# Value pairs of a windowed attention filled inside SBUF instead of through DRAM

## Chip, cores and metric

The kernel runs on 8 cores of one Trainium2 chip. Each core works on one batch row; nothing passes between the cores. The metric is the device time of the slowest core, in microseconds.

## The reference, cut to what matters

A first block (linear attention and a mixture of eight experts) and a sparse attention come before; they are not touched. What follows is a stack of six layers, each a windowed attention and a feed-forward part. Per batch row there are 256 tokens of width 128, 16 heads of width 64, and windows of 32 tokens:

```python
def look(t):                      # each window sees the window before it and itself
    p = jnp.pad(t, ((0, 0), (0, 0), (1, 0), (0, 0), (0, 0)))
    return jnp.concatenate([p[:, :, :nw], p[:, :, 1:]], axis=3)
bk2, bv2 = (look(bk), look(bv))
...
sim = jnp.einsum('bhwie,bhwje->bhwij', bq, bk2) * QK_SCALE
attn = jax.nn.softmax(jnp.where(mask, -jnp.finfo(sim.dtype).max, sim), -1)
out = jnp.einsum('bhwij,bhwje->bhwie', attn, bv2)
...
for i in range(DEPTH):            # DEPTH = 6
    x = attn_layer(shift_tokens(x), Wqkv[i], qs[i], ksc[i], Wo[i]) + x
    x = ffn_layer(shift_tokens(x), ln_g[i], ln_b[i], W1[i], b1[i], W2[i], b2[i]) + x
```

The concatenation `bv2` is what the change is about: window g needs the 32 value rows of window g-1 (the lower half) and its own 32 rows (the upper half), 64 rows of 64 columns per head.

## The kernel before, in words

The stack is cut into 12 units, two per layer: unit v = 2l + c handles layer l and the token half c (128 tokens, four windows). Each engine has a program of its own. Within a program the steps of neighbouring units are interleaved by hand-written slot tables (`PE_AT`, `ACT_AT`, `DVE_AT`, `POOL_AT`, `SP_AT`): unit v starts at slot `STARTS[v]`, 86 slots after the one before, and a step is emitted at the start slot plus its number in the table. So an engine's order is fixed, and one late step holds whatever stands behind it on the engine.

The path of the values in a unit: PE multiplies (`values`, the lines L706, L707 and L710 shared with the q and k products) into a bank of PSUM; ACT copies the two halves of 512 columns into `vn` (`evacuate_v`, L1060), which has one token per partition. SP stores each half to `v_rows` in DRAM (`store_values`, L1750) and, when both stores of the unit have landed, loads them back into `v2` (`pair_values`, L1766). There, partitions 64r to 64r+31 hold the window before and 64r+32 to 64r+63 the own window, for the column half r; the four windows g lie side by side along the free axis. Four loads fill a `v2`, the two of `lower = 0` (window before) and the two of `lower = 1` (own window). There are two buffers of `v2`, one for each c. Then PE's `attend` (L780) of the first half of the heads waits for all four loads and for the transposed probabilities `pT` (ACT, L1085).

SP issues everything in order, and its order per layer is: stores and loads of the unit c = 0; the first store of c = 1; its second store; then `load_rest` of the next layer (`w_rest`: the weights `wo`, `w1` and three pieces of `w2`, L1693, L1695, L1697; in layers 1 to 4); then the loads of the pairs of c = 1; then `load_projections` (`w_proj`: L1682, L1686) of the layer after the next, once the split of the weights before it is done.

Of the kernel before, what the change touches and what calls it, by code (L numbers as in the profile page):

```python
# [7 lines left out]
F32 = mybir.dt.float32  # L8
# [4 lines left out]
ACT = mybir.ActivationFunctionType  # L13
# [4 lines left out]
P = 128  # L18
D = 128
S = 256  # L20
TC = S // P
# [16 lines left out]
DEPTH, HEADS, DH, WIN = 6, 16, 64, 32  # L38
INNER = HEADS * DH
# [5 lines left out]
NW = P // WIN  # L45
# [118 lines left out]
class Slots:  # L164
# [5 lines left out]
    def to(self, step):  # L170
        while self.now < self.at[step]:
# [23 lines left out]
               z_out=226))  # L195
POOL_AT = (dict(cos0=0, cos1=0, add0=0, add1=0, cos2=0, add2=6, cos3=18, add3=23, lo0=71, lo1=74, lo2=75),
           dict(cos0=0, cos1=0, add0=0, add1=0, cos2=0, add2=8, cos3=14, add3=17, lo0=35, lo1=37, lo2=43))
SP_AT = (dict(st0=0, st1=18, pair0=33, pair1=69, w_proj=116, w_rest=139, out=278),
         dict(st0=1, st1=29, pair0=53, pair1=67, w_proj=76, w_rest=178, out=210))


SIGNALS = (
# [8 lines left out]
    "pe_s smax exp pe_pT pT pe_o att pe_oT oT pe_wo z_mid ln_xc ln_sq ln_var ln_sd hn pe_w1 gelu hh pe_w2 z_out "  # L211
    "final pe_out out_rows own_dve own_act "
    "ld_ident ld_x ld_first ld_rows ld_wmod0 ld_wmod0r ld_wmod1 ld_qkv0 ld_w0 ld_rf ld_const ld_gain ld_gate ld_in0 ld_in1 ld_out0 ld_out1 "
    "ld_proj ld_rest0 ld_rest1 v2_0 v2_1 st_v0 st_v1 st_out").split()

N_W0 = 5
N_PROJ = 3
# [5 lines left out]
PAIR_DMAS = 4  # L223
# [4 lines left out]
class Kernel:  # L228
# [47 lines left out]
    def ring(self, name, n, shape, dt=F32):  # L276
        return [self.sb(f"{name}{k}", shape, dt) for k in range(n)]
# [64 lines left out]
    def stack_buffers(self):  # L342

        ring = self.ring
        self.raw, self.rt, self.t2 = (self.sb(n, [P, 2 * INNER]) for n in ("raw", "rt", "t2"))
        self.sq_r = ring("sq", 2, [P, INNER])
        self.rn_r = ring("rn", 2, [P, 2 * HEADS])
        self.qT_r = ring("qT", 2, [P, HP, P])
        self.kT = ring("kT", 2, [P, HP, WIN + S])
        self.p_r = ring("p", 2, [P, HP, 2, 2 * WIN])  # L350
        self.sm_r = ring("sm", 2, [P, 4, HEADS])
        self.vn = self.sb("vn", [P, INNER])
        self.v2_r = ring("v2", 2, [P, NW, HP * DH])
        self.pT = self.sb("pT", [P, HP, P])
        self.oT = self.sb("oT", [P, INNER // P, P])
        self.lnf = ring("lnf", 2, [P, 2, P])
        self.hn = ring("hn", 2, [P, P])
        self.hh = ring("hh", 2, [P, NJ, P])
        self.o_rows = self.sb("o_rows", [P, TC, D])
        self.v_rows = self.nc.dram_tensor("v_rows", (2, S, 2, INNER // 2), F32).ap()  # L360

    def share(self, early, late):
        with ExitStack() as self.early:
# [58 lines left out]

def pair_count(v):

    return 16 * PAIR_DMAS * (v // 2 + 1)


def pe_program(k):
# [263 lines left out]
    def unit(v):  # L692
# [76 lines left out]
        def attend(h):  # L769
            pair = k.pair[h]  # L770
            if v == 0:
                pe.wait_ge(s["zero_kv"], ZEROS)
            if h == 0:
                pe.wait_ge(s[f"v2_{c}"], pair_count(v))
            pe.wait_ge(s["pT"], 2 * v + h + 1)
            for i in range(HP // 2):
                hp, at = h * HP // 2 + i, 256 + i * DH
                for g in range(NW):
                    for r, rows in enumerate(halves):
                        e = pe.matmul(pair[WIN * g:WIN * (g + 1), r, at:at + DH],  # L780
                                      k.pT[rows, hp, WIN * g:WIN * (g + 1)],
                                      k.v2_r[c][rows, g, hp * DH:(hp + 1) * DH], start=True, stop=True)
            e.then_inc(s["pe_o"], 1)
# [142 lines left out]
def act_program(k):  # L926
    act, s = k.nc.scalar, k.s
# [100 lines left out]
    def unit(v):  # L1028
        l, c = divmod(v, TC)
# [25 lines left out]
        def evacuate_v(r):  # L1055
            j = 2 * v + r
            act.wait_ge(s["pe_v"], j + 1)
            if r == 0 and v:
                act.wait_ge(s[f"st_v{1 - c}"], 32 * ((v + 1) // 2))
            act.activation(k.vn[:, r * 512:(r + 1) * 512], k.one.at["v", j][:, :], ACT.Copy).then_inc(s["vn"], 1)  # L1060

        def evacuate_qk(n):
            src, h = four(k.one.at["qkT", QK_EVACS * v + n]), n // 2
# [63 lines left out]
        t = Slots(ACT_AT[c])  # L1127
# [5 lines left out]
        square(0)  # L1133
        yield from t.to("v0")
        evacuate_v(0)
        yield from t.to("raw2")
        raw(2)
# [5 lines left out]
        square(1)  # L1143
        yield from t.to("v1")
        evacuate_v(1)
        yield from t.to("norm1")
        norm(1)
# [526 lines left out]
def sp_program(k):  # L1674
    sp, s, a = k.nc.sync, k.s, k.a

    def load_projections(l):
        w, raw = a["L1_ffn_Wqkv"][l], k.w_raw
        if l:

            sp.wait_ge(s["w_lo"], NCHUNK * l)
        sp.dma_start(raw[:, 0:4, :].rearrange("p n e -> p (n e)"), w[:, 0:2 * INNER]).then_inc(s["ld_proj"], 16)  # L1682

        src = w[:, 2 * INNER:].rearrange("d (hp r e) -> d r hp e", r=2, e=DH)
        for r in range(2):
            sp.dma_start(raw[:, 4 + r, :].rearrange("d (hp e) -> d hp e", e=DH), src[:, r, :, :])\  # L1686
                .then_inc(s["ld_proj"], 16)

    def load_rest(l):
        par = l % 2  # L1690
        if l >= 2:
            sp.wait_ge(s["pe_w2"], TC * (l - 1))
        sp.dma_start(k.wo[par][:, :, :], a["L1_ffn_Wo"][l].rearrange("(m p) n -> p m n", p=P))\  # L1693
            .then_inc(s[f"ld_rest{par}"], 16)
        sp.dma_start(k.w1[par][:, :], a["L1_ffn_W1"][l]).then_inc(s[f"ld_rest{par}"], 16)  # L1695
        for j, (at, n) in enumerate(DIC):
            sp.dma_start(k.w2[par][0:n, j, :], a["L1_ffn_W2"][l][at:at + n, :]).then_inc(s[f"ld_rest{par}"], 16)  # L1697
# [43 lines left out]
    def unit(v):  # L1741
        l, c = divmod(v, TC)

        def store_values(r):
            if c == 0 and r == 0 and l >= 2:

                for n in range(TC):
                    sp.wait_ge(s[f"v2_{n}"], 16 * PAIR_DMAS * (l - 1))
            sp.wait_ge(s["vn"], 2 * v + r + 1)
            sp.dma_start(k.v_rows[l % 2, c * P:(c + 1) * P, r, :], k.vn[:, r * 512:(r + 1) * 512])\  # L1750
                .then_inc(s[f"st_v{c}"], 16)

        def pair_values(lower):

            if lower == 0:
                sp.wait_ge(s[f"st_v{c}"], 32 * (l + 1))
                if v >= 2:
                    sp.wait_ge(s["pe_o"], 2 * (v - 1))
                elif v == 0:
                    sp.wait_ge(s["zero_kv"], ZEROS)  # L1760
            g0 = 1 if c == 0 and lower == 0 else 0
            first = (NW * c + g0 - 1 + lower) * WIN
            for r in range(2):
                at = 2 * WIN * r + WIN * lower
                src = k.v_rows[l % 2, first:first + (NW - g0) * WIN, r, :].rearrange("(g j) e -> j g e", j=WIN)
                sp.dma_start(k.v2_r[c][at:at + WIN, g0:, :], src).then_inc(s[f"v2_{c}"], 16)  # L1766

        t = Slots(SP_AT[c])
        yield from t.to("st0")
        store_values(0)  # L1770
        yield from t.to("st1")
        store_values(1)
        yield from t.to("pair0")
        pair_values(0)
        yield from t.to("pair1")
        pair_values(1)
        yield from t.to("w_proj")
        if c == 1 and l < DEPTH - 2:
            load_projections(l + 2)
        yield from t.to("w_rest")  # L1780
        if c == 0 and 1 <= l < DEPTH - 1:
            load_rest(l + 1)
        yield from t.to("out")
        if l == DEPTH - 1:
            sp.wait_ge(s["out_rows"], c + 1)
            sp.dma_start(k.out[c * P:(c + 1) * P, :], k.o_rows[:, c, :]).then_inc(s["st_out"], 16)

    interleave([(STARTS[v], unit(v)) for v in range(NU)])
    sp.wait_ge(s["st_out"], 16 * TC)

# [74 lines left out]
```

## Time and profile before

| what | us |
|---|---|
| median of 3 runs | 344.65 (341.69 to 344.69) |
| profiled execution | 341.23 |
| its span on the slowest core (core 3) | 339.9 |
| spans of the eight cores | 328.3 to 339.9 |
| PE, DVE, ACT, POOL busy, share of core 3's span | 90, 71, 71, 58 % |

The time is that of the slowest core, so a span of another core tells what the same program takes when less goes against it. A busy share is a mean over the whole span; the first 80 us belong to the blocks that are not touched.

### The profile page before, as it was taken

The page shows a single profiled execution, that of the slowest core. Times are in us where ns is not written, and L with a number is a line of the kernel's source. Part 1 is how long each engine was busy: PE and PEld are TensorE (multiplying, and loading weights), DVE is VectorE, ACT ScalarE, POOL GpSimd, SP SyncE. Part 2 cuts the span into 40 slices and gives each one's busy share as a digit, 9 for nine tenths or more (in the row PEclk, how much of TensorE's full clock was granted, in tenths as well). Part 3 has the DMA queues.
Part 4 walks back from the last instruction along what each step waited for, and adds up shares of the span by engine and source line. Part 5 has one row for each costly group of instructions (what it writes and reads, how often), then busy time and mean ns, then how long its engine had stood idle before and what let it go on. Part 6 is the DMA issues. An engine that isn't in the chain of part 4 may idle for free.

```text
span 339.9 us, 11623 instructions; the slowest of 8 cores (328.3 to 339.9 us)
## 1 busy us (share of the span) xinstructions
PE 304.6 (90%) x4789; PEld 247.1 (73%) x4789; DVE 241.1 (71%) x496; ACT 240.5 (71%) x472; POOL 198.0 (58%) x189
## 2 busy tenths in 40 slices
PE   8998999889689898997899988998999997999896
PEld 8767899778567767675676766777777765777695
DVE  1636411467679798888688889698978986888823
ACT  3215456426458987989589888998989895888725
POOL 1239132104979597695766949597785957539000
PEclk9969989999999999999799999999999997999999
DMA  5889940410501565038750468408771291412400
GB/s 107 229 186 298 265 125 1 153 34 23 144 7 65 125 191 169 34 104 190 206 140 33 129 155 251 111 36 207 204 201 31 84 210 51 117 27 80 111 2 15
DMA packets 37793, 41.22 MB, mean 121 GB/s; under 512 B 14873, under 2 KB 24942, under 8 KB 36974
## 3 DMA queue, kind: packets, MB, share of 16 engines
q1 hardware_dynamic: 37732, 40.49, 44.8%
q8 instruction: 38, 0.62, 0.8%
q14 instruction: 13, 0.11, 0.1%
q10 hardware_dynamic: 10, 0.00, 0.0%
HBM read 34.06 MB, written 6.42 MB: 119 GB/s over the span
## 4 chain that ended last, share of the span: by engine, by line
PE 52%; ACT 11%; DMA 11%; DVE 9%; issue 7%; SPq 6%; POOL 4%; POOLq 0%; DVEq 0%
DMA v<-v_rows 9%; PE pair L780 6%; PE bank L706 5%; PE bank L707 4%; PE bank L710 4%; PE bank L811 4%; PE bank L766 3%; PE bank L789 3%; PE pair L606 3%; PE bank L595 3%; SPq L1697 2%; PE pair L820 2%; PE pair L595 2%; PE bank L732 2%; PE bank L606 2%
## 5 line engine op out<-in xcount | busy, mean ns | idle before, releaser
L1626 POOL TENSOR_TENSOR rt<-raw,rot 128x512 f32<-128x512 f32 x48 | 67.3, 1407 | 36.6 <-ACT raw L1039 36.3
L1608 POOL TENSOR_TENSOR w_lo<-w_raw,w_hi 128x512 fp32r<-128x512 f32 x36 | 46.7, 1299 | 58.4 <-ACT w_hi L951 58.4
L1638 POOL TENSOR_TENSOR rt<-rt,t 128x512 f32<-128x512 f32 x48 | 69.1, 1450 | 2.0
L1438 DVE SCALAR_TENSOR_TENSOR rt<-rn,rt 128x512 f32<-128x512 f32 x48 | 43.9, 916 | 4.5 <-POOL rt L1638 4.2
L1424 DVE TENSOR_TENSOR t<-bank,rot 128x512 f32<-128x512 f32 x48 | 32.7, 685 | 4.7 <-ACT raw L1039 3.9
L1039 ACT ACTIVATE raw<-bank 128x512 f32<-128x512 f32 x48 | 28.6, 598 | 10.0 <-PE bank L710 9.0
L706 PE MATMUL bank<-w_hi,x_parts 128*128 128x512 f32 x72 | 33.6, 467 | 0.9 <-DVE x_parts L1244 0.8
L732 PE MATMUL bank<-const,rt 128*128 128x128 f32 x192 | 28.9, 278 | 3.8 <-DVE rt L1438 3.8
L780 PEld LDWEIGHTS pair<-v,pT 64*32 64x32 f32 x1536 | 16.9, 106 | 17.0 <-issue 9.7
L710 PE MATMUL bank<-w_hi,x_parts 128*128 128x512 f32 x72 | 29.2, 406 | 0.0
L707 PE MATMUL bank<-w_lo,x_parts 128*128 128x512 f32 x72 | 29.2, 405 | 0.0
L1431 DVE TENSOR_REDUCE rn<-sq 128x16 f32<-128x1024 f32 x24 | 29.0, 1208 | 0.2 <-ACT sq L1046 0.2
L780 PE MATMUL pair<-v,pT 64*32 64x64 f32 x1536 | 21.3, 226 | 7.6 <-DMA v<-v_rows 4.5
L811 PE MATMUL bank<-oT,wo 128*128 128x128 f32 x192 | 24.6, 280 | 1.8 <-ACT oT L1092 1.7
L732 PEld LDWEIGHTS bank<-const,rt 128*128 128x128 f32 x192 | 21.4, 141 | 6.0 <-issue 4.4
L811 PEld LDWEIGHTS bank<-oT,wo 128*128 128x128 f32 x192 | 22.5, 191 | 4.3 <-issue 2.5
L1046 ACT ACTIVATE sq<-raw 128x1024 f32<-128x1024 f32 x24 | 25.2, 1051 | 0.4
L951 ACT ACTIVATE w_hi<-w_raw 128x512 fp32r<-128x512 f32 x36 | 22.4, 622 | 0.2
L798 PE MATMUL bank<-hn,w 128*128 128x128 f32 (+1 forms) x144 | 21.2, 285 | 0.7
L757 PE MATMUL pair<-kT,qT 64*32 64x64 f32 x1536 | 20.8, 224 | 0.9 <-ACT kT L1073 0.5
L798 PEld LDWEIGHTS bank<-hn,w 128*128 128x128 f32 (+1 forms) x144 | 17.0, 178 | 4.9 <-issue 2.0
L934 ACT ACT_TABLE_LOAD x14 | 18.0, 1283 | 2.9 <-issue 2.7
(235 smaller groups left out, 671.5 us busy)
## 6 DMA issues: line engine op xcount, KB each, us to landing
v<-v_rows SPq DMA_DIRECT2D x36, 256.0 KB, 5.4
w_raw<-in_L_ffn_Wqkv_dram SPq DMA_DIRECT2D x6, 1024.0 KB, 6.6
v_rows<-vn SPq DMA_DIRECT2D x24, 256.0 KB, 2.3
w_raw<-in_L_ffn_Wqkv_dram SPq DMA_DIRECT2D x12, 256.0 KB, 7.5
wo<-in_L_ffn_Wo_dram SPq DMA_DIRECT2D x6, 512.0 KB
v<-v_rows SPq DMA_DIRECT2D x12, 192.0 KB, 3.2
w_in<-in_L_ffn_W_in_dram SPq DMA_DIRECT2D x2, 1024.0 KB, 11.5
w<-in_L_ffn_W_dram SPq DMA_DIRECT2D x6, 341.0 KB
```

Source lines behind the costliest of these rows:

```text
L706: pe.matmul(bank[:, :], x_hi, w_hi, start=True, stop=False)
L707: pe.matmul(bank[:, :], x_hi, w_lo, start=False, stop=False)
L710: return pe.matmul(bank[:, :], x_lo, w_hi, start=False, stop=True)
L732: e = pe.transpose(tok(bank, i), tok(k.rt, 4 * n + i), k.ident)
L780: e = pe.matmul(pair[WIN * g:WIN * (g + 1), r, at:at + DH], k.pT[rows, hp, WIN * g:WIN * (g + 1)], k.v2_r[c][rows, g, hp * DH:(hp + 1) * D ...
L798: e = pe.matmul(bank[0:n, h * P:(h + 1) * P], k.w1[par][:, h * DI + at:h * DI + at + n], k.hn[c][:, :], start=True, stop=True)
L811: e = pe.matmul(bank[:, 0:P], k.wo[par][:, n, :], k.oT[:, n, :], start=(n == 0), stop=(n == INNER // P - 1))
L1424: dve.tensor_tensor(pairs(k.t2[:, chunk(n)]), pairs(raw)[:, :, ::-1, :], sinv, ALU.mult).then_inc(s["rot_sin"], 1)
L1438: dve.scalar_tensor_tensor(out=x, in0=rn, scalar=MOST, in1=x, op0=ALU.min, op1=ALU.mult)\
L1608: pool.tensor_tensor(k.w_lo[l % 2][:, i, :], k.w_raw[:, i, :], k.w_hi[l % 2][:, i, :], ALU.subtract)\
L1626: pool.tensor_tensor(heads(k.rt[:, chunk(n)]), heads(k.raw[:, chunk(n)]), cosv, ALU.mult)\
L1638: pool.tensor_tensor(k.rt[:, chunk(n)], k.rt[:, chunk(n)], k.t2[:, chunk(n)], ALU.add)\
```

## The change

The DRAM tensor `v_rows` and both stores are gone. `vn` becomes a ring of two, one for each token half. SP fills `v2` from `vn` itself, window by window and column half by column half: 16 transfers per unit (14 for c = 0, whose first window has none before it), each 32 partitions of 2 KB, which is 64 KB. The window before the first one of c = 1 comes from the other buffer, the last window of c = 0. ACT's copy into a `vn` now waits for the pair transfers that read this buffer; SP's wait ahead of the pairs is for the second copy into `vn`, no longer for the stores to land. The slots of the two stores disappear from SP's table, the other slots stay.

```diff
-SP_AT = (dict(st0=0, st1=18, pair0=33, pair1=69, w_proj=116, w_rest=139, out=278),
-         dict(st0=1, st1=29, pair0=53, pair1=67, w_proj=76, w_rest=178, out=210))
+SP_AT = (dict(pair0=33, pair1=69, w_proj=116, w_rest=139, out=278),
+         dict(pair0=53, pair1=67, w_proj=76, w_rest=178, out=210))
...
-        self.vn = self.sb("vn", [P, INNER])
+        self.vn = self.ring("vn", 2, [P, INNER])
...
-        self.v_rows = self.nc.dram_tensor("v_rows", (2, S, 2, INNER // 2), F32).ap()
...
 def pair_count(v):
 
-    return 16 * PAIR_DMAS * (v // 2 + 1)
+    l, c = divmod(v, TC)
+    return 16 * ((l + 1) * 4 * NW - (0 if c else 2 * (l + 1)))
...
         def evacuate_v(r):
             j = 2 * v + r
             act.wait_ge(s["pe_v"], j + 1)
-            if r == 0 and v:
-                act.wait_ge(s[f"st_v{1 - c}"], 32 * ((v + 1) // 2))
-            act.activation(k.vn[:, r * 512:(r + 1) * 512], k.one.at["v", j][:, :], ACT.Copy).then_inc(s["vn"], 1)
+            if r == 0 and v >= 2:
+                act.wait_ge(s[f"v2_{c}"], pair_count(v - 2))
+                if c == 0:
+                    act.wait_ge(s["v2_1"], pair_count(v - 1))
+            act.activation(k.vn[c][:, r * 512:(r + 1) * 512], k.one.at["v", j][:, :], ACT.Copy).then_inc(s["vn"], 1)
...
-        def store_values(r):
-            if c == 0 and r == 0 and l >= 2:
-
-                for n in range(TC):
-                    sp.wait_ge(s[f"v2_{n}"], 16 * PAIR_DMAS * (l - 1))
-            sp.wait_ge(s["vn"], 2 * v + r + 1)
-            sp.dma_start(k.v_rows[l % 2, c * P:(c + 1) * P, r, :], k.vn[:, r * 512:(r + 1) * 512])\
-                .then_inc(s[f"st_v{c}"], 16)
-
         def pair_values(lower):
 
             if lower == 0:
-                sp.wait_ge(s[f"st_v{c}"], 32 * (l + 1))
+                sp.wait_ge(s["vn"], 2 * v + 2)
                 if v >= 2:
                     sp.wait_ge(s["pe_o"], 2 * (v - 1))
                 elif v == 0:
                     sp.wait_ge(s["zero_kv"], ZEROS)
-            g0 = 1 if c == 0 and lower == 0 else 0
-            first = (NW * c + g0 - 1 + lower) * WIN
-            for r in range(2):
-                at = 2 * WIN * r + WIN * lower
-                src = k.v_rows[l % 2, first:first + (NW - g0) * WIN, r, :].rearrange("(g j) e -> j g e", j=WIN)
-                sp.dma_start(k.v2_r[c][at:at + WIN, g0:, :], src).then_inc(s[f"v2_{c}"], 16)
+            for g in range(NW):
+                if lower:
+                    own, at = c, g
+                elif g:
+                    own, at = c, g - 1
+                elif c:
+                    own, at = c - 1, NW - 1
+                else:
+                    continue
+                src = k.vn[own][at * WIN:(at + 1) * WIN, :]
+                for r in range(2):
+                    to = 2 * WIN * r + WIN * lower
+                    sp.dma_start(k.v2_r[c][to:to + WIN, g, :], src[:, r * 512:(r + 1) * 512]).then_inc(s[f"v2_{c}"], 16)
...
-        yield from t.to("st0")
-        store_values(0)
-        yield from t.to("st1")
-        store_values(1)
```

## Rows read from the trace of the kernel before

**Rows 1.** Spans of four of the eight cores, with mean granted clock.

```profile
core 1: 330.6 us, clock 0.982
...
core 3: 339.9 us, clock 0.977
...
core 6: 333.2 us, clock 0.980
core 7: 338.6 us, clock 0.985
```

**Rows 2.** Chain that ended last, core 3, by line.

```profile
DMA v<-v_rows 9%; PE pair L780 6%; PE bank L706 5%; PE bank L707 4%; PE bank L710 4%; PE bank L811 4%; PE bank L766 3%; PE bank L789 3%; PE pair L606 3%; PE bank L595 3%; SPq L1697 2%; PE pair L820 2%; PE pair L595 2%; PE bank L732 2%; PE bank L606 2%
```

**Rows 3.** Waits of `attend`, core 3, then core 1: total us, times, longest.

```profile
PE pair L780 <- DMA v<-v_rows: 4.5, 3, 2.4
...
PE pair L780 <- DMA v<-v_rows: 0.5, 1, 0.5
```

**Rows 4.** Timeline, PE, core 3: first `attend` of units 0, 3, 4, 11.

```profile
101.44 0.86 PE L780 MATMUL pair<-v,pT 64*32 64x64 f32 x64
...
161.18 0.77 PE L780 MATMUL pair<-v,pT 64*32 64x64 f32 x55 [1.71 <-DMA v<-v_rows]
...
183.48 0.86 PE L780 MATMUL pair<-v,pT 64*32 64x64 f32 x64
...
321.17 0.85 PE L780 MATMUL pair<-v,pT 64*32 64x64 f32 x64 [0.78 <-ACT pT L1085]
```

**Rows 5.** Stretch, core 3: its length, busy engines, granted clock, DMA share, GB/s.

```profile
164.00:167.00 3.00, 3.00 (x8) 2.01 (x7) 1.15 (x2) 1.39 (x3) 0.71 (x2) 0.51 1.20 285
```

**Rows 6.** Timeline, PE: `attend` of units 0 and 11 on core 1, core 7.

```profile
101.69 0.86 PE L780 MATMUL pair<-v,pT 64*32 64x64 f32 x64
...
311.85 0.91 PE L780 MATMUL pair<-v,pT 64*32 64x64 f32 x64 [0.78 <-ACT pT L1085]
...
103.56 0.86 PE L780 MATMUL pair<-v,pT 64*32 64x64 f32 x64
...
319.79 0.95 PE L780 MATMUL pair<-v,pT 64*32 64x64 f32 x64 [0.78 <-ACT pT L1085]
```

**Rows 7.** Timeline, ACT, core 3: second value copy of units 3, 4, 5, 11.

```profile
147.15 0.59 ACT L1060 ACTIVATE vn<-bank 128x512 f32<-128x512 f32 x1
...
170.33 0.61 ACT L1060 ACTIVATE vn<-bank 128x512 f32<-128x512 f32 x1
...
189.75 0.59 ACT L1060 ACTIVATE vn<-bank 128x512 f32<-128x512 f32 x1
...
309.91 0.59 ACT L1060 ACTIVATE vn<-bank 128x512 f32<-128x512 f32 x1
```

**Rows 8.** Timeline, SP's issues, core 3, behind unit 3's second store.

```profile
148.15 0.43 SPq L1693 DMA_DIRECT2D wo<-in_L_ffn_Wo_dram  x1
...
149.34 2.89 SPq L1697 DMA_DIRECT2D w<-in_L_ffn_W_dram  x3
152.34 2.83 SPq L1766 DMA_DIRECT2D v<-v_rows  x4
```

**Rows 9.** Landing of a unit's four pair loads: unit 3, then unit 4.

```profile
DMA to landing us min/median/max: 5.6/6.5/7.5
...
DMA to landing us min/median/max: 2.8/4.1/5.2
```

**Rows 10.** The 24 stores: issue ns min/median/max, then landing.

```profile
L1750 SPq DMA_DIRECT2D v_rows<-vn x24: 332/338/3630, 83.6 to 310.5; - x24
...
DMA to landing us min/median/max: 2.0/2.3/6.7
```

**Rows 11.** Issues of 64 KB loads at the start (first, third), then landing.

```profile
L1704 SPq DMA_DIRECT2D w_q<-in_L_attn_Wq_dram x1: 432/432/432, 2.2 to 2.2; - x1
...
L1704 SPq DMA_DIRECT2D w_v<-in_L_attn_Wv_dram x1: 429/429/429, 3.1 to 3.1; - x1
...
DMA to landing us min/median/max: 2.9/2.9/3.1
```

More of the change, by code:

```diff
@@ L213 @@
     "ld_ident ld_x ld_first ld_rows ld_wmod0 ld_wmod0r ld_wmod1 ld_qkv0 ld_w0 ld_rf ld_const ld_gain ld_gate ld_in0 ld_in1 ld_out0 ld_out1 "
-    "ld_proj ld_rest0 ld_rest1 v2_0 v2_1 st_v0 st_v1 st_out").split()
+    "ld_proj ld_rest0 ld_rest1 v2_0 v2_1 st_out").split()
 N_W0 = 5
```

## Prediction

> **What bounds the kernel now.** I read the spans of the cores first [rows 1]. The same program takes 330.6 us on core 1 and 339.9 us on core 3; the time is that of the slowest core, so the question is what makes the slow cores slow. The chain that ended last on core 3 [rows 2] names the loads of the value pairs as its largest single entry, 9% of the span. That share is an upper bound at most: where another path is nearly as late, a step on the chain can vanish and give back little. What was lost is better read from the waits [rows 3]: PE's `attend` stood still for the pair loads for 4.5 us on core 3 and for 0.5 us on core 1.
>
> The wait costs more than its length. From the first `attend` of unit 0 to that of unit 11, core 3 takes 321.17 - 101.44 = 219.7 us [rows 4], core 1 takes 311.85 - 101.69 = 210.2 us and core 7 319.79 - 103.56 = 216.2 us [rows 6]. What lies outside this stretch is 120.2 us on core 3, 120.4 on core 1 and 122.4 on core 7 (span less stretch). So the whole excess of core 3 over core 1, 9.5 us, arises among these units. It is twice the 4.5 us of waiting. One reason can be seen: behind the wait of 1.71 us at 161.18 [rows 4] the granted clock of PE is 0.51 in the stretch 164 to 167 [rows 5], that is the lower of its two levels (1.2 instead of 2.4 GHz), while PE is busy all the time; its products there take twice as long until the clock is back.
>
> Why the pairs are late is seen in unit 3 (c = 1). The second value copy ends at 147.15 + 0.59 = 147.74 [rows 7]. SP then issues the store and, ahead of the pair loads, the five weight loads of `w_rest`, from 148.15 to 149.34 + 2.89 = 152.23 [rows 8]. The pair loads follow at 152.34 and share the DMA engines with those weights: they land 5.6 to 7.5 us after issue, while in unit 4 (c = 0), which has no weights ahead of it, it is 2.8 to 5.2 us [rows 9]. PE would have begun `attend` at 161.18 - 1.71 = 159.47.
>
> **The change part by part.** I call the end of the second value copy T, and the time from T to where PE is ready for `attend` the budget. For c = 1 it is 159.47 - 147.74 = 11.7 us (unit 3), and for the last unit 321.17 - (309.91 + 0.59) = 10.7 us; for c = 0 it is 183.48 - (170.33 + 0.61) = 12.5 us (unit 4) [rows 4, 7].
>
> *Removed: the stores and the way through DRAM.* Two issues of 0.34 us a unit, and 2.3 us to landing [rows 10], which lie between T and the pair loads. All of it is on the way T to `attend`.
>
> *Moved: `w_rest`.* With the stores gone, nothing of c = 1 stands ahead of it on SP. It is issued behind the pairs of c = 0, as soon as the unit before has finished its feed-forward (its wait on `pe_w2`). In layer 2 T of c = 0 is 170.94; its transfers are issued by about 178 (next paragraph), and T of c = 1 is 189.75 + 0.59 = 190.34 [rows 7]. The issues of these five loads took 4.1 us [rows 8], so they end near 182, 8 us ahead of the next pairs, and only a load that is still under way after that could touch them: I take nothing. If that cover goes (the wait on `pe_w2` ends late), the price is again the up to 4.1 us of issue ahead of the pairs. `w_proj` keeps its place behind the pairs of c = 1; it is now issued after 16 transfers instead of four, but it waits for the weight split in any case.
>
> *Added: 16 issues (14 for c = 0) and SBUF to SBUF transfers.* The trace has no transfer from SBUF to SBUF and no burst of 16, so I bound it. An issue: 0.34 us for the stores, whose shape is nearest (two dimensions, rows of 2 KB) [rows 10]; 0.45 us from one 64 KB load to the next at the start, (3.1 - 2.2) / 2 [rows 11]; at worst 2.89 / 3 = 0.96 us, of three loads issued into a full queue [rows 8]. I take 0.43, the duration of an issue in rows 11, near the upper of the two close rows. Landing: 2.0 to 2.3 us (stores, read from `vn`) up to 3.1 us (64 KB loads) [rows 10, 11]; I take 2.5. With the last issue starting 15 x 0.43 = 6.5 us after T, the pairs are complete at T + 9.0 us for c = 1, and at 13 x 0.43 + 2.5 = T + 8.1 us for c = 0. The bounds are 15 x 0.34 + 2.0 = 7.1 and 15 x 0.96 + 3.1 = 17.5 us. Do the transfers queue behind each other? The three 64 KB loads of rows 11 were issued 0.45 us apart and landed 2.9, 2.9 and 3.1 us after issue, so hardly; and four loads with the same bytes as a unit's pairs landed within 5.2 us of their issue [rows 9], so the bytes move faster than 16 issues are given out. The issue train sets the end, and 9.0 us is below each budget: 2.7 us are left for c = 1, 1.7 for the last unit, 4.4 for c = 0. What is late next is PE itself.
>
> The Trainium skill speaks against this change: DMA: Bandwidth & Descriptors, Rules for kernel authors, says that many small transfers are to be coalesced, and that under 64 KB one pays mostly overhead. If that overhead were paid one transfer after the other, the pairs would come far behind the budget (last rival); by rows 11 it is paid side by side.
>
> *Added: ACT's wait for the pairs that read the buffer.* The copy of unit v (c = 0) waits for the pairs of unit v - 1. On PE the product that it copies stands behind `attend` of v - 1, which waits for the same transfers; so the wait has ended when ACT comes to it. Queued behind it are the q and k copies of the unit; price nothing, by order on PE and not by a time. Without this order it would be the lateness of the pairs once more.
>
> *Sum.* Every core then runs the stretch as core 1 does, less its own 0.5 us of waiting: 210.2 - 0.5 = 209.7 us. Core 3: 120.2 + 209.7 = 329.9; core 7: 122.4 + 209.7 = 332.1, the slowest. Core 6 had 333.2 us [rows 1], and small stalls of other causes will stay on some core; I add 1 us. Span 333.1, plus 1.3 us around it (341.23 - 339.9): 334.4 us. The profiled execution before lay 3.4 us below the median of the runs; the lateness of loads from DRAM is a likely part of that scatter, so I forecast 334.5 us for the runs too, 2.9% below the median of 344.65.
>
> **The rivals.**
> 1. *The wait goes but the slowest core stays slow.* Half of core 3's excess is clock and follow-up stalls, which I put down to the pairs. If other waits (weights arriving late, for one) cause them, only the pure waiting of 4.5 us goes on core 3, and core 7 keeps 338.6: about 338 to 340 of span, 339.5 to 341 us. For it: cores differ by more than their waits. Against: core 1 has the same program and work without the excess. Chance 0.14.
> 2. *Slower: the issue train is longer than the budget.* Place: SP, between T and `attend`, in each unit. With p per issue and 2.5 us to landing, c = 1 has a stall of 15p + 2.5 - 11.7. It begins at p = 0.61; six units of it eat up the 9.5 us gained at 15p + 2.5 - 11.7 = 1.6, p = 0.72; beyond, it is slower. At p = 0.96 a unit c = 1 loses 15 x 0.96 + 2.5 - 11.7 = 5.2 us and c = 0 loses 13 x 0.96 + 2.5 - 12.5 = 2.5 us, together 6 x 5.2 + 5 x 2.5 = 44 us, 378 us in all, and more by the lower clock behind each stall. For it: the issues in rows 8. Against: those were issued while two larger loads were under way; here nothing else is in the queue at T. Chance 0.08.
> 3. *Transfers one at a time.* If each ends before the next begins, at 2.0 us [rows 10], a c = 1 unit takes 32 us, c = 0 28 us: 6 x 20.3 + 5 x 15.5 = 199 us more, above 530. Rows 11 speak against it. Chance 0.02. (It is what the rule of the Trainium skill quoted above would come to at its worst.)
>
> **How the numbers follow.** The forecast has 0.76: 329 us (all cores near core 1, quick start) to 338 us (two more microseconds of stalls, runs above profile). The range 329 to 342 takes in rival 1; the 0.10 of rivals 2 and 3 and some of the tails stay out. About 1% is what a measurement of this kernel can tell from no change: 341.2 us and below is faster. Rival 1 lies on that border, I split it: faster 0.78, same 0.12, slower 0.10.
>
> **What would show it.** Right: no or hardly any wait of `attend` for transfers into `v` on all cores; SP's 16 issues in 5.5 to 7 us directly behind the second value copy; `w_rest` issued ahead of that copy; spans of all cores within 4 us, at 329 to 333. Wrong: issues of more than 0.6 us, landings above 5 us, `attend` waiting in units of both halves, or spans above 338 without a wait for the pairs. The forecast fails first if SBUF to SBUF transfers of 32 partitions land much later than the rows here suggest.

## Result and profile after

The changed kernel takes 350.65 us (median of 10 runs, 347.73 to 353.31), the kernel before on the same chip 341.83 (10 runs, 338.25 to 344.69). The ratio is 1.0247 [1.0198, 1.0296]: 2.5% slower, where 334.5 us and a gain had been forecast. A repetition on another chip (below) gave 1.0353 [1.0263, 1.0442]. Times are medians of all runs where no single one is named, while the ratios, and the median spans of cores given below, leave out executions and cores in which a die shows a lower granted clock.

The profiled execution took 350.88 us. Spans of the cores (rows 1 of before):

```profile
core 1: 338.0 us, clock 0.976
...
core 3: 333.0 us, clock 0.991
...
core 6: 349.6 us, clock 0.976
```

The chain that ended last, slowest core 6, by engine and then by line (beside [rows 2]):

```profile
PE 42%; SPq 21%; DVE 10%; ACT 8%; DMA 8%; issue 7%; POOL 3%; POOLq 0%; DVEq 0%
SPq L1766 20%; DMA v<-vn 6%; PE pair L780 6%; PE bank L706 4%; PE bank L710 3%; PE bank L707 3%; PE pair L606 3%; PE bank L766 3%; PE bank L789 3%; PE pair L820 2%; PE bank L595 2%; DMA rf_rows<-in_L_attn_rw_dram 2%; POOL rt L1628 2%; PE bank L606 2%; DVE rn L1433 1%
```

In [rows 2] the largest entry was the landing of the pairs (DMA, 9%). Now the landing has 6%, and SP's queue, giving out the transfers, has 20%. The waits of `attend` (total us, times, longest), core 6 and then core 3:

```profile
PE pair L780 <- DMA v<-vn: 14.9, 7, 3.4
...
PE pair L780 <- DMA v<-vn: 5.7, 6, 1.7
```

They are 5.7 us on the best core and 14.9 on the worst, against 0.5 and 4.5 in [rows 3]. The other cores lie between. The timeline of PE, core 6: first `attend` of unit 0 and of units 1, 3, 4, 5, 7, 9, 11.

```profile
103.38 0.86 PE L780 MATMUL pair<-v,pT 64*32 64x64 f32 x64
...
125.06 1.18 PE L780 MATMUL pair<-v,pT 64*32 64x64 f32 x64 [3.36 <-DMA v<-vn]
...
166.99 0.86 PE L780 MATMUL pair<-v,pT 64*32 64x64 f32 x64 [2.34 <-DMA v<-vn]
...
187.17 0.86 PE L780 MATMUL pair<-v,pT 64*32 64x64 f32 x64 [0.31 <-DMA v<-vn]
...
208.51 0.86 PE L780 MATMUL pair<-v,pT 64*32 64x64 f32 x64 [3.15 <-DMA v<-vn]
...
249.52 0.86 PE L780 MATMUL pair<-v,pT 64*32 64x64 f32 x64 [1.56 <-DMA v<-vn]
...
289.31 0.86 PE L780 MATMUL pair<-v,pT 64*32 64x64 f32 x64 [1.54 <-DMA v<-vn]
...
328.18 0.86 PE L780 MATMUL pair<-v,pT 64*32 64x64 f32 x64 [2.60 <-DMA v<-vn]
```

All six units of the second half (c = 1) wait, 1.5 to 3.4 us each; of the units c = 0 only unit 4 waits, 0.31 us. The stretch from unit 0 to unit 11 is 328.18 - 103.38 = 224.8 us, 15.1 us above the forecast 209.7, and the waits are 14.9 us. On all eight cores the stretch less these waits is 209.2 to 211.2 us, so here the loss is the waiting itself. The clock adds nothing behind unit 3's wait, unlike [rows 5]: it is 1.00 in that stretch (same columns as there):

```profile
166.00:169.00 3.00, 2.01 (x72) 1.79 (x73) 2.42 (x5) 1.21 (x2) 3.00 (x3) 1.00 0.84 243
```

What SP did, core 6: its timeline around units 2 and 3, then the pair transfers of units 1, 3, 5, 7, 9 and 11 from the view of one tile (issue in ns, min/median/max; first and last start).

```profile
133.63 9.77 SPq L1766 DMA_DIRECT2D v<-vn  x14
143.45 0.59 SPq L1695 DMA_DIRECT2D wo<-in_L_ffn_Wo_dram  x1
...
144.74 1.28 SPq L1699 DMA_DIRECT2D w<-in_L_ffn_W_dram  x3
153.04 12.49 SPq L1766 DMA_DIRECT2D v<-vn  x16
165.57 0.58 SPq L1684 DMA_DIRECT2D w_raw<-in_L_ffn_Wqkv_dram  x1
```

```profile
L1766 SPq DMA_DIRECT2D v<-vn x16: 507/592/1950, 110.1 to 121.5; - x16
...
L1766 SPq DMA_DIRECT2D v<-vn x16: 518/591/1968, 153.0 to 164.9; - x16
...
DMA to landing us min/median/max: 1.9/2.0/3.4
...
L1766 SPq DMA_DIRECT2D v<-vn x16: 513/591/1662, 193.7 to 204.2; - x16
...
DMA to landing us min/median/max: 1.9/2.0/4.3
...
L1766 SPq DMA_DIRECT2D v<-vn x16: 513/591/1377, 236.4 to 246.5; - x16
...
L1766 SPq DMA_DIRECT2D v<-vn x16: 513/591/1752, 276.2 to 287.3; - x16
...
L1766 SPq DMA_DIRECT2D v<-vn x16: 507/591/1602, 315.7 to 326.2; - x16
```

`w_rest` is out before the second half's values exist, as forecast (L1695 to L1699 at 143.45 to 146.02). In unit 3 the second value copy ends at 152.42 + 0.59 = 153.01, T (second row below). The sixteenth issue starts at T + 11.9, and PE, ready at 166.99 - 2.34 = T + 11.6, gets the pairs at T + 14.0. An issue takes 0.59 us, 0.63 from start to start, and one or two in each of these trains are held, that is, take 1.1 to 2.0 us. ACT's copies hold up nothing: in units 1 to 5 the only idle time ahead of one is the 0.60 us for PE in the first row (timeline of ACT, core 6).

```profile
128.52 0.60 ACT L1062 ACTIVATE vn<-bank 128x512 f32<-128x512 f32 x1 [0.60 <-PE bank L710]
...
152.42 0.59 ACT L1062 ACTIVATE vn<-bank 128x512 f32<-128x512 f32 x1
```

### The profile page after: what moved, and what is told of

Its sections match the earlier page's. It is cut to its first block, busy times and chain, and to the rows that moved or that the text cites. A ratio compares the mean times of both kernels' runs of the same rounds, so it can differ in the third digit from the quotient of the medians.

```text
span 349.6 us, 11726 instructions; the slowest of 8 cores (333.0 to 349.6 us)
## 1 busy us (share of the span) xinstructions
PE 303.5 (87%) x4789; PEld 247.9 (71%) x4789; DVE 245.2 (70%) x496; ACT 240.7 (69%) x472; POOL 198.4 (57%) x189
## 4 chain that ended last, share of the span: by engine, by line
PE 42%; SPq 21%; DVE 10%; ACT 8%; DMA 8%; issue 7%; POOL 3%; POOLq 0%; DVEq 0%
SPq L1766 20%; DMA v<-vn 6%; PE pair L780 6%; PE bank L706 4%; PE bank L710 3%; PE bank L707 3%; PE pair L606 3%; PE bank L766 3%; PE bank L789 3%; PE pair L820 2%; PE bank L595 2%; DMA rf_rows<-in_L_attn_rw_dram 2%; POOL rt L1628 2%; PE bank L606 2%; DVE rn L1433 1%
## 5 line engine op out<-in xcount | busy, mean ns | idle before, releaser
L1610 POOL TENSOR_TENSOR w_lo<-w_raw,w_hi 128x512 fp32r<-128x512 f32 x36 | 48.6, 1350 | 61.0 <-ACT w_hi L951 61.0
L1640 POOL TENSOR_TENSOR rt<-rt,t 128x512 f32<-128x512 f32 x48 | 67.7, 1422 | 2.0
L780 PE MATMUL pair<-v,pT 64*32 64x64 f32 x1536 | 21.5, 231 | 16.7 <-DMA v<-vn 14.9
L706 PE MATMUL bank<-w_hi,x_parts 128*128 128x512 f32 x72 | 32.6, 453 | 0.8 <-DVE x_parts L1246 0.6
L710 PE MATMUL bank<-w_hi,x_parts 128*128 128x512 f32 x72 | 28.6, 398 | 0.0
L707 PE MATMUL bank<-w_lo,x_parts 128*128 128x512 f32 x72 | 28.4, 395 | 0.0
L1087 ACT ACTIVATE pT<-bank 128x512 f32<-128x512 f32 x24 | 14.3, 596 | 14.9 <-PE bank L766 14.9
L1464 DVE TENSOR_TENSOR p<-pair,sm 128x512 f32<-128x512 f32 x24 | 16.5, 686 | 8.1 <-PE pair L780 7.8
## 6 DMA issues: line engine op xcount, KB each, us to landing
w_in<-in_L_ffn_W_in_dram SPq DMA_DIRECT2D x2, 1024.0 KB, 11.1
```

The lines of the kernel that those rows point to most:

```text
L706: pe.matmul(bank[:, :], x_hi, w_hi, start=True, stop=False)
L707: pe.matmul(bank[:, :], x_hi, w_lo, start=False, stop=False)
L710: return pe.matmul(bank[:, :], x_lo, w_hi, start=False, stop=True)
L780: e = pe.matmul(pair[WIN * g:WIN * (g + 1), r, at:at + DH], k.pT[rows, hp, WIN * g:WIN * (g + 1)], k.v2_r[c][rows, g, hp * DH:(hp + 1) * D ...
L1610: pool.tensor_tensor(k.w_lo[l % 2][:, i, :], k.w_raw[:, i, :], k.w_hi[l % 2][:, i, :], ALU.subtract)\
L1640: pool.tensor_tensor(k.rt[:, chunk(n)], k.rt[:, chunk(n)], k.t2[:, chunk(n)], ALU.add)\
```

## Experiments

The theory after the result: *a transfer from SBUF to SBUF costs SP 0.6 us and more to issue, and the train of 16 is longer than the budget between T and `attend`.* Rivals: the bytes or the landings are slow; the weights at their new place delay the pairs; the way inside SBUF is slow in itself.

### What an issue costs

**e4_alone.** To the kernel before, at the end, bursts of transfers are added on SP, each burst waited for; only their issue times matter.

```diff
+    def sbuf_32(n):
+        burst([(v2[0][to:to + WIN, g, 0:n], vn[WIN * g:WIN * (g + 1), 0:n]) for to, g in here])
+
+    sbuf_32(512)
+    burst([(v2[0][to:to + WIN, g, :], d) for (to, g), d in zip(here, in_dram)])
+    burst([(d, vn[WIN * g:WIN * (g + 1), 0:512]) for (to, g), d in zip(here, in_dram)])
+    sbuf_32(128)
+    burst([(v2[m][to:to + WIN, 0:2, :].rearrange("p g e -> p (g e)"), vn[0:WIN, :])
+           for m in range(2) for to in (0, 2 * WIN, WIN, 3 * WIN)])
+    burst([(v2[m][:, g, :], vn[:, 0:512]) for m in range(2) for g in range(NW)])
+    burst([(v2[m][:, g, :], rows[0, 0:P, 0, :]) for m in range(2) for g in range(NW)])
```

> The kernel before, and behind its end bursts of transfers on an otherwise idle core, each burst waited for: 12 SBUF to SBUF of 32 x 2 KB, 12 DRAM to SBUF of the same shape, 12 SBUF to DRAM of it, 12 SBUF to SBUF of 32 x 512 B, 8 SBUF to SBUF of 32 x 4 KB, 8 SBUF to SBUF of 128 x 2 KB, 8 DRAM to SBUF of 128 x 2 KB, then 4 single ones. Only the issue and landing times are of interest, not the total. Theory (issue cost is SP's and belongs to the kind SBUF to SBUF): 0.59 us for all SBUF to SBUF bursts whatever their bytes, 0.34 to 0.43 for the ones with DRAM on one side. Rival (bytes or partitions): 32 x 512 B much shorter than 32 x 4 KB, or all bursts of 32 partitions alike whichever memory.

One tile's transfers, core 2: SBUF to SBUF 64 KB, DRAM to SBUF 64 KB, SBUF to DRAM 64 KB, then SBUF to SBUF of 16, 128 and 256 KB, then DRAM to SBUF of 256 KB.

```profile
L1800 SPq DMA_DIRECT2D v<-vn x12: 590/590/660, 350.9 to 358.0; - x12
...
L1800 SPq DMA_DIRECT2D v<-v_rows x12: 351/421/423, 360.0 to 365.0; - x12
...
L1800 SPq DMA_DIRECT2D v_rows<-vn x12: 302/422/485, 367.2 to 372.5; - x12
...
L1800 SPq DMA_DIRECT2D v<-vn x12: 519/590/592, 374.2 to 381.1; - x12
...
L1800 SPq DMA_DIRECT2D v<-vn x8: 507/592/594, 382.9 to 387.3; - x8
...
L1800 SPq DMA_DIRECT2D v<-vn x8: 534/608/614, 389.7 to 394.2; - x8
...
L1800 SPq DMA_DIRECT2D v<-v_rows x8: 348/432/612, 396.9 to 400.2; - x8
```

From start to start (last less first, over count less one): 7.1 / 11 = 0.65 us from SBUF to SBUF, 5.0 / 11 = 0.45 from DRAM, 5.3 / 11 = 0.48 into DRAM. With 512 B instead of 2 KB a row it is 6.9 / 11 = 0.63, with 128 KB 0.63, with 256 KB on 128 partitions 0.64. So the price belongs to an issue with SBUF on both sides, from 16 to 256 KB, and it is there with nothing else under way. With DRAM on one side an issue takes 0.42 us (64 KB), near the 0.43 that the forecast took.

**e6_two_queues.** To the kernel before, at the end: eight transfers from SP alone, then eight from SP while ACT's queue gives out eight others.

```diff
+    act.wait_ge(s["alone"], 128)
+    for dst, src in moves(k, 1):
+        act.dma_start(dst, src).then_inc(s["alone_act"], 16)
```

> The kernel before, and behind its end 8 transfers SBUF to SBUF of 32 x 2 KB from SP alone, then 8 more from SP with 8 from ACT's queue at the same time. Only the issue times are of interest. If the cost sits in each issuing engine, both keep 0.63 us from issue to issue; if it sits in something that both share, the two together get on at 0.63 us, so 1.2 us each.

```profile
L1801 SPq DMA_DIRECT2D v<-vn x8: 574/576/654, 338.2 to 342.6; - x8
L1804 SPq DMA_DIRECT2D v<-vn x8: 508/576/577, 344.6 to 348.8; - x8
L1201 ACTq DMA_DIRECT2D v<-vn x8: 597/598/662, 344.6 to 349.1; - x8
```

One tile's transfers, core 5: both trains run side by side, each at its own pitch (0.60 and 0.64 us), and land within 2.0 to 2.3 us. The cost sits in the issuing engine, not in something that the two share. The Trainium skill (DMA: Bandwidth & Descriptors, Rules for kernel authors) says that spreading transfers over issuing engines saves issue time and nothing else. e6 agrees on the issue time; whether anything else is saved no run here tests. In this kernel issue time is what is short.

### Whether the end of the train decides

**e3_half_as_many.** Eight transfers of 32 rows of 4 KB in place of 16 of 2 KB: the same bytes, half the issues. The kernel leaves out that each window needs its own values: the second half of each row it moves is not the one that the attention needs. Its output differs from the reference's, and it stands for its time alone.

```diff
-            for g in range(NW):
...
+            for first in (0, 2):
+                some = slice(1 if first == c == lower == 0 else first, first + 2)
...
+                src = k.vn[own][at * WIN:(at + 1) * WIN, 0:(some.stop - some.start) * 512]
```

> The changed kernel with half as many transfers of twice the size: 8 per unit, 32 partitions of 4 KB (the first for c = 0 of 2 KB), same bytes in all, same place and wait. The second half of each row is not the one that the attention needs, so the values under the attention differ from the reference's. Theory (each issue costs SP the same, whatever its bytes): 8 issues at 0.63 us, pairs complete at T + 7 us, no wait, ratio 0.97 to 0.985. Rival (the 0.63 us is the bytes' own time, so SP is held by transfers that drain slowly): issues of 1.2 us, train as long as before, ratio 1.02.

Page of e3, issues (KB each, us to landing):

```profile
v<-vn SPq DMA_DIRECT2D x84, 128.0 KB, 2.4
...
v<-vn SPq DMA_DIRECT2D x12, 64.0 KB, 2.0
```

The profiled run took 336.71 us, another one 337.64, against 341.60 for the one run of the kernel before that can be set beside them. The spans of the profiled run are 326.5 to 335.4 us. `attend` waits nowhere for the pairs, and the stretch is 209.4 to 209.9 us on all eight cores. With the bytes unchanged the waits are gone, so bytes and landings were not the cause.

**e2_half_by_half, e7_half_by_half_again, e10_half_by_half_third.** All 16 transfers, unchanged in size; the eight of the first column half are issued behind the first value copy, the eight of the second behind the second. One kernel, three chips.

```diff
-        def pair_values(lower):
-            if lower == 0:
-                sp.wait_ge(s["vn"], 2 * v + 2)
+        def pair_values(r):
+            sp.wait_ge(s["vn"], 2 * v + r + 1)
+            if r == 0:
...
+            for lower in range(2):
+                to = 2 * WIN * r + WIN * lower
+                for g in range(NW):
```

> The changed kernel with the same 16 transfers in another order: the 8 (7) that need only the first half of the value columns are issued behind the first value copy, some 5 us earlier, the other 8 (7) behind the second. Theory (the train of issues, 0.63 us each, is what is late): only 8 issues are left behind T, pairs complete at T + 8 x 0.63 + 2.0 = T + 7.1 us, under the budget of 11.7 us, no wait for v, ratio 0.97 to 0.985 against the kernel before. Rival (the transfers themselves are slow, or the moved weights hurt): the last landings stay 12 us behind T and the time stays near that of the changed kernel, 1.02.

> The same kernel as the half-by-half one before, on record again for a time with an interval. Its trace had no wait of attend for transfers on any core. Theory: the time of a kernel without these waits, 334 to 338 us, ratio 0.97 to 0.985. Rival (waits gone, but something else is as late): ratio 0.99 to 1.0.

> The half-by-half kernel once more on another chip, for a time beside the kernel before. Theory (no waits for the pairs left, all else as before): ratio 0.975 to 0.99, cores at 327 to 336 us where the clock is undisturbed. Rival: 0.99 to 1.01.

The first two give no ratio. e2 has one time beside it, 338.1 us; the median span of the cores is 331.2 us against 333.8 before (e2) and 330.6 against 333.9 (e7). The third gave 336.67 us (334.38 to 337.65), 0.9855 [0.9792, 0.9917] of the kernel before: faster than both kernels. On no core of the three profiled runs do the products of `attend` wait for the pairs; its weight loads wait once, 0.4 us on one core of e7. Of e10, slowest core 4: SP's train of unit 3, the chain by engine, and `attend` of units 0 and 11.

```profile
144.71 10.97 SPq L1766 DMA_DIRECT2D v<-vn  x16
```

```profile
PE 51%; DVE 17%; ACT 14%; issue 8%; POOL 4%; DMA 4%; SPq 1%; POOLq 0%; DVEq 0%; ACTq 0%
```

```profile
104.02 0.86 PE L780 MATMUL pair<-v,pT 64*32 64x64 f32 x64
...
314.35 0.85 PE L780 MATMUL pair<-v,pT 64*32 64x64 f32 x64 [0.78 <-ACT pT L1087]
```

SP is as busy issuing as in the changed kernel, and single issues are still held (one of 1.5 us in this train), but the train begins 4.9 us ahead of T (149.61 here) and ends at T + 6.1. SP's share of the chain falls from 21% to 1%. The stretch is 314.35 - 104.02 = 210.3 us, and 209.4 to 211.2 over the eight cores, against the 209.7 that the forecast had.

### What the moved weights do

**e9_weights_back.** The changed kernel with `w_rest` where it was, between T and the pairs of c = 1.

```diff
+                if c == 1 and 1 <= l < DEPTH - 1:
+                    load_rest(l + 1)
...
-        if c == 0 and 1 <= l < DEPTH - 1:
-            load_rest(l + 1)
```

> The changed kernel with one part undone: in layers 1 to 4 the five weight loads are issued again between the second value copy of c = 1 and its pairs, as in the kernel before. Theory (what counts on the way from T to attend is what SP has to issue in between): 3.5 to 4.5 us more of waiting in each of the four units, plus the lower clock behind, so 16 to 22 us more than the changed kernel, ratio 1.07 to 1.09 against the kernel before. The move of the weights was then a gain inside the change that the train of issues ate up. Rival (the weights' place does not matter): as the changed kernel, 1.02 to 1.035.

366.59 us, 1.0686 [1.0548, 1.0824] of the kernel before. `attend` waits 16.0 to 24.1 us per core. The move is a gain inside the change, 3 to 4% by this ratio and the two of the changed kernel (1.0247 and 1.0353, on other chips); without it the loss would have been near 7%.

**e5_weights_first, e11_weights_first_again.** The kernel before, way through DRAM and all; only the weights are issued earlier, ahead of the second half's stores. (`w_proj` has no work in this table; its slot moves so that it no longer holds back `w_rest`.)

```diff
-SP_AT = (dict(st0=0, st1=18, pair0=33, pair1=69, w_proj=116, w_rest=139, out=278),
+SP_AT = (dict(st0=0, st1=18, pair0=33, pair1=69, w_proj=75, w_rest=80, out=278),
```

> The kernel before with two slots changed (w_proj 75 and w_rest 80 in the table of c = 0, where w_proj has no work), so that the five weight loads now really stand ahead of the stores of c = 1 on SP; the way through DRAM stays. Theory (in the kernel before the pairs of c = 1 were late because the weights stood between the values and them): landings of the pairs as in c = 0 in all units, 2.8 to 5.3 us, hardly a wait of attend, spans of 328 to 334 us, ratio 0.97 to 0.985. Rival (the spread of the cores has another cause): waits gone, spans still up to 340, ratio 0.99 to 1.0.

> The kernel before with the five weight loads ahead of the stores of c = 1, once more, for a time beside the kernel before. Its trace had no wait of attend for the pairs on any core. Theory (the gain lies in the order on SP, not in the way through DRAM): the same ratio as half by half, 0.98 to 0.99. Rival (staying inside SBUF is worth something by itself): 0.99 to 1.0.

`attend` waits for no pair on any core in either. The median span of the cores is 330.6 us against 333.9 before in e5, and 331.5 against 334.5 in e11. For neither is there a ratio. e11 has one time to set beside e10's, that of the profiled execution: 335.74 us, spans 329.5 to 334.4. One execution gives no interval. It lies in e10's range all the same, and its stretch is 209.4 to 211.1 us over the eight cores, where e10's is 209.4 to 211.2. So most or all of e10's gain over before is to be had by the order on SP alone, with the values still passing through DRAM. SP's order in e11, core 4, unit 3:

```profile
140.28 0.40 SPq L1693 DMA_DIRECT2D wo<-in_L_ffn_Wo_dram  x1
...
146.07 5.25 SPq L1750 DMA_DIRECT2D v_rows<-vn  x2
153.08 1.76 SPq L1766 DMA_DIRECT2D v<-v_rows  x4
```

**e1_early_weights** was a miss. It set `w_rest=80` alone, to the same end.

```diff
-SP_AT = (dict(st0=0, st1=18, pair0=33, pair1=69, w_proj=116, w_rest=139, out=278),
+SP_AT = (dict(st0=0, st1=18, pair0=33, pair1=69, w_proj=116, w_rest=80, out=278),
```

> The kernel before with one number changed: the weights of the next layer are issued behind the pairs of c = 0 (slot 80 instead of 139), so ahead of the stores of c = 1 and no longer between its stores and its pair loads. The way through DRAM stays. Theory (the pairs of c = 1 were late because of the weights ahead of them): pairs land near T + 9 us in both halves, hardly a wait of attend for v, spans of 329 to 333 us and a ratio of 0.97 to 0.985. Rival (the weights are not the cause, or the excess of the slow cores is not the waits): the landing times stay at 5.6 us and more in c = 1, or they fall and the time stays within 1%.

A unit passes its slots in the order of the program text, and `w_proj=116` stands before `w_rest`: the order on SP stayed that of before (`wo` at 146.79 us behind the stores, the pairs at 149.95). The profiled run took 345.26 us. So it is a second profile of the kernel before. On its slowest core (core 2, 343.9 us) the products of `attend` wait for no pair at all; PE stands still in the middle of a group of products, timeline of PE and one stretch:

```profile
158.43 1.16 PE L757 MATMUL pair<-kT,qT 64*32 64x64 f32 x61 [3.21 <-issue]
```

```profile
160.00:163.00 3.00, 3.00 (x9) 2.08 (x8) 2.17 (x5) 1.65 (x3) 0.38 (x1) 0.50 0.90 294
```

"Issue" means that no semaphore explains the wait. The DMA engines were 90% busy right behind it, and the granted clock was 0.50, the lower level, as in [rows 5]. So in the old order not all of a slow core's excess is `attend` waiting for pairs.

### The result again

**e8_changed_again.** The changed kernel on the chip of e5, e6 and e7.

> The changed kernel itself, beside the other two on the same chip. If the train of issues is what counts, it stays 1.02 to 1.03 of the kernel before, with attend waiting in all c = 1 units.

353.21 us; ratio 1.0353 [1.0263, 1.0442]; waits of `attend` 3.8 to 13.5 us per core. The median span of the cores is 344.0 us against 333.9.

## Why the prediction was wrong

**What bounds the kernel before: right, with a second part.** The excess of the slow cores arises where weights and pairs are loaded together, and it goes when they are kept apart (e5, e11, e10). It is not only the wait in [rows 3]; e1 shows idle time of PE that no semaphore explains. Which transfer or fetch causes that idle time stays open.

**The removed way through DRAM and the moved weights: right.** The stores are gone, `w_rest` is out 7 us ahead of T, and e9 shows that the move was worth having. It cost a little at one place: in unit 4 the weights issued right behind the 14 transfers may have delayed the last one, and `attend` waited 0.31 us.

**ACT's new wait at nothing: right.** No value copy of ACT waited for a transfer.

**Transfers that overlap, 2.5 us to landing: right.** The median is 2.0 us, with up to 4.3 for single ones. The last transfers of units 1, 5 and 7, with `w_proj` issued right behind them, took 3.5, 4.3 and 3.0 us, but that of unit 3, with the same behind it, 2.0; units 9 and 11 have nothing behind and took 2.0.

**The issue at 0.43 us: wrong, and this is the step that failed.** I took the price of the nearest rows [rows 10, 11], and all of them have DRAM on one side. The train of 15 pitches came to 11.4, 11.9, 10.5, 10.1, 11.1 and 10.5 us in the six units c = 1 of core 6 (first to last start), mean 10.9, where I had 6.5. Of the 4.4 us, 2.9 are the steady pitch (0.56 + 14 x 0.63 = 9.4) and 1.5 the held issues. From the last issue to `attend` it was 2.0 to 4.3 us, mean 2.8, against 2.5. Together the pairs come at T + 13.7 instead of T + 9.0, and the budget of 11.7 us, which was read rightly (11.6 in unit 3), is overrun. The steady pitch alone would have used this budget up without overrunning it: 9.4 and a landing of 2.0 make T + 11.4, an estimate from these rows, and only the last unit would have waited for long. What turned a margin of 2.7 us into a wait in every unit is the steady pitch and the held issues together, with single late landings.

That is the second rival, to which I gave 0.08: it began at p = 0.61 and was to be slower from p = 0.72. The mean pitch was 10.9 / 15 = 0.73. At the steady 0.63 it would have cost 0.25 us a unit; the held issues carried the mean past 0.72. By its formula six units then lose 6 x 1.75 = 10.5 us; core 6 lost 14.9, since the landing was 0.3 us longer, the last unit's budget shorter (9.9 us here), and one unit c = 0 waited too. Against the 9.5 us to be gained that is 5 us more; the other 4.6 us of the 9.7 us between the two spans lie outside the stretch (349.6 - 224.8 = 124.8 us against 120.2), where the cores of each kernel differ by several microseconds anyway. My reason against it, that the issues of [rows 8] were given out behind larger loads, spoke only of its upper bound. Of those three one took 1.96 us and the others 0.43 and 0.42, so the row showed one long issue, and no row shows the full queue that I named. I took a value near the lower end of a term that ran from 0.34 to 0.96 us, while the middle, 0.65, lay above the 0.61 at which the rival begins; a chance of 0.08 was far too low for that.

**The sum: right in its premise.** With the waits gone, the stretch is 210.3 us on e10's slowest core and that kernel takes 336.67 us, near the 334.5 forecast for a kernel whose pairs are in time.

**The rule of the Trainium skill** (DMA: Bandwidth & Descriptors, Rules for kernel authors: coalesce small transfers, under 64 KB one pays mostly overhead) was right in its direction. The transfers here have 64 KB, just its limit, and e3, with 128 KB each, goes the way it points. What the traces add is where it is paid: not in the landings, which overlap, but on the issuing engine, 0.63 to 0.65 us per transfer from 16 to 256 KB (e4).

**Open.** What holds single issues for 1 to 2 us, 1.5 us of each train on core 6. One of them, DMA traffic of core 6 around the hold at 161.66, with a block of code (queue 8) among the transfers:

```profile
q8 instruction: 1, 0.02, 3.7%
...
v<-vn SPq DMA_DIRECT2D x3, 64.0 KB, 3.4
```

On the eight cores of this execution 117 of the 1440 pair transfers took 0.9 us or more to issue. A block of code of 16 KB was being fetched during every one of the 117, and during 94 of the other 1323. In the bursts of e4 and e6 no such block was fetched during an issue, and no issue was held. So hold and fetch go together throughout; that the fetch is the cause is not shown, since no run moves or shrinks the code.

## What to carry to other kernels

Count the issues of the engine that gives transfers out, and price each by a row with the same kind of memory at both ends; a train of small transfers ends at its last issue plus one landing, and that has to be compared with the time until the first reader, with room for single issues that are held. If it is too long, begin it when the first part of the source is ready, or make fewer transfers. And before a path is replaced, look at what stands ahead of it in its queue: moving other loads out of the way was worth 3 to 4% here (e9), and alone may be worth the whole gain (e11, one execution).

## Not expected of the hardware

- An issue on SP with SBUF at both ends took 0.63 to 0.65 us from start to start in bursts of 16 to 256 KB a transfer, on 32 and on 128 partitions; with DRAM at one end 0.45 to 0.48 (e4).
- Trains on SP's and ACT's queues ran side by side at 0.60 and 0.64 us without slowing each other (e6).
- A 64 KB transfer from SBUF to SBUF landed 2.0 us after its issue (median of 180), the stores to DRAM after 2.3 [rows 10].
